# Attention with a mixture of experts: one key block turned on TensorE, Wv loaded by units, early steps spaced

**Profiler page.** How to read it: one execution, slowest core, us unless ns; L and a number is a source line. 1 busy time by engine, 2 the same in 40 slices (tenths; PEclk the granted TensorE clock), 3 DMA queues, 4 the chain that set the end, 5 groups by cost and what they waited for, 6 DMA issues and landing times.

```text
span 1284.8 us, 18844 instructions; the slowest of 8 cores (1262.2 to 1284.8 us)
## 1 busy us (share of the span) xinstructions
PE 1137.4 (89%) x6360; PEld 579.4 (45%) x6360; DVE 580.6 (45%) x1276; ACT 464.2 (36%) x899; POOL 265.7 (21%) x439
## 2 busy tenths in 40 slices
PE   4978998789988989998875779799999999989896
PEld 1555763334433434443322324344665556655432
DVE  3556355256656656576573754411111111101386
ACT  1345435134444544546353535412322223222200
POOL 4310111010121022121130032250112221221241
PEclk9899999899999999999896989899999999999989
DMA  9865546657786786977789796498299999999988
GB/s 176 198 195 114 125 116 110 104 111 136 144 166 159 129 183 156 204 161 182 146 161 167 117 135 117 78 184 149 55 223 227 220 233 220 226 235 204 293 284 328
DMA packets 248028, 220.74 MB, mean 172 GB/s; under 512 B 186868, under 2 KB 193140, under 8 KB 247928
## 3 DMA queue, kind: packets, MB, share of 16 engines
q0 software_dynamic: 51888, 124.83, 45.2%
q1 hardware_dynamic: 196040, 94.65, 35.2%
HBM read 174.35 MB, written 47.19 MB: 172 GB/s over the span
## 4 chain that ended last, share of the span: by engine, by line
PE 52%; DMA 16%; DVE 12%; ACT 9%; issue 7%; SPq 2%; POOL 1%; DVEq 0%; another core or an unknown queue 0%; ACTq 0%; POOLq 0%
PE po L1186 10%; PE sp L1163 9%; PE po L643 9%; PE sp L828 7%; PE sp L580 6%; DMA PT<-P 5%; DMA gb<-Y,lohi 5%; PE po L522 4%; DVE per_unit L598 3%; PE po L704 3%; ACT P L610 2%; DMA WKT<-wkt 2%; DVE O L656 2%; SPq L289 1%; PE sp L992 1%
## 5 line engine op out<-in xcount | busy, mean ns | idle before, releaser
L643 PE MATMUL po<-XN,PT 128*128 128x512 bf16 x1064 | 253.9, 393 | 53.0 <-DMA PT<-P 38.0
L580 PE MATMUL sp<-XT,QT 128*128 128x512 bf16 x1064 | 243.7, 381 | 10.8 <-DMA XT<-XN 6.9
L643 PEld LDWEIGHTS po<-XN,PT 128*128 128x128 bf16 x1064 | 105.6, 101 | 193.7 <-issue 81.5
L580 PEld LDWEIGHTS sp<-XT,QT 128*128 128x128 bf16 x1064 | 102.2, 98 | 133.6 <-issue 17.3
L1199 DVE COPY ys<-po 128x1024 f32<-128x1024 f32 x35 | 42.9, 1225 | 222.6 <-PE po L1186 222.6
L828 PE MATMUL sp<-QT,WGU 128*128 128x512 bf16 x512 | 114.6, 384 | 8.4 <-DVE HB L843 8.4
L656 DVE SCALAR_TENSOR_TENSOR O<-O,per_unit,po 128x512 f32<-128x512 f32 x112 | 80.6, 742 | 52.3 <-PE po L643 50.0
L608 ACT ACTIVATE per_unit<-nm,s_q 128x1 f32<-128x1 f32 x72 | 21.2, 295 | 225.2 <-DVE nm L605 98.4
L1170 ACT ACTIVATE hT<-sp 128x640 bf16<-128x640 f32 x64 | 44.9, 704 | 115.2 <-PE sp L1163 111.4
L598 DVE TENSOR_REDUCE per_unit<-sp 128x1 f32<-128x1024 f32 (+1 forms) x72 | 83.5, 1160 | 2.0 <-DVE sp L596 0.5
L610 ACT ACTIVATE P<-sp,per_unit 128x1024 bf16<-128x1024 f32 (+1 forms) x72 | 76.8, 1067 | 14.3 <-DMA QT<-P 3.7
(11 more groups left out here) (162 smaller groups left out, 1368.8 us busy)
## 6 DMA issues: line engine op xcount, KB each, us to landing
Y<-ys SPq DMA_DIRECT2D x40, 512.0 KB, 8.2
O<-xkv POOLq DMA_DIRECT2D x68, 256.0 KB, 6.6
xs<-xkv POOLq DMA_DIRECT2D x56, 256.0 KB
xn<-G SPq DMA_DIRECT2D x8, 1280.0 KB, 19.6
xr<-xkv POOLq DMA_DIRECT2D x16, 512.0 KB, 4.8
W<-w1p POOLq DMA_DIRECT2D x32, 256.0 KB, 15.9
W<-w2p POOLq DMA_DIRECT2D x32, 256.0 KB, 17.9
SW<-w1p POOLq DMA_DIRECT2D x32, 256.0 KB, 22.8
```

Source lines behind the costliest of these rows:

```text
L580: fn = lambda e, d=d, h=h: e.matmul(sp[j][:, h * 512:h * 512 + 512], QT[:, d * 2048 + t * 128:d * 2048 + t * 128 + 128], xt_of(kb)[:, h * ...
L643: fn = lambda e, c=c, h=h, i=i: e.matmul(ring[i], PT[p][:, c * 128:c * 128 + 128], xn_at(kb, c)[:, h * 512:h * 512 + 512], start=(c == 0), ...
```

**Old kernel.**

| what | value |
| --- | --- |
| median of 3 runs | 1275.22 us (1270.7 to 1277.96) |
| profiled execution, its own time | 1286.34 us |
| its span, slowest core | 1284.8 us (others from 1262.2) |
| TensorE matmul busy | 1137.4 us, 89% |
| VectorE, ScalarE busy | 580.6 us, 464.2 us |
| the eight pieces of Wv issued | 191.4 to 220.2 us |
| their time to landing, median | 8.1 us |
| block 7's eight DMA transposes issued | 705.4 to 738.7 us |

**Task.**

```python
x = x + attn(layernorm(x), W, b)     # q, k, v = x@W + b; softmax(q k^T / 32, causal) v
h = layernorm(x)
routed = sum over the top 2 of 8 experts e: p_e * (silu(h @ w1[e]) @ w2[e])
shared = sigmoid(h @ sgw) * ((silu(h @ gate) * (h @ up)) @ down)
x = x + routed + shared
```

**Patch.** Three things. Block 7's eight tiles are turned by TensorE (a transpose with an identity matrix, evicted by ScalarE) in units 68 and 69, four in each, and not by the DMA queue; the identity is loaded in unit 67 into the place of block 5's turned keys. Each of the eight pieces of Wv waits on the DMA-issuing engine for the scores of its own unit, 9 to 16. The statistics and norms of query tiles 2 and 3 move from ahead of the first projection into it, the steps behind the units are 5, 7, 7, ... where they were 9, 9, 5, ..., and the third projection moves from unit 2 to unit 3.

```diff
+    def norm_steps(jobs):
+        out_ = []
+        for i in range(len(jobs) + 1):
+            out_ += [lambda i=i: ln_stats(jobs[i])] if i < len(jobs) else []
+            out_ += [lambda i=i: ln_norm(jobs[i - 1], False)] if i > 0 else []
+        return out_
...
+    ident1, d_ident = at("ident1", 128, BF16, 131072), slots("ident", 1)[0]
...
-    def pe_turn(jb, b, free):
-        PE.wait(jb["normed"], k_id0, free)
+    def pe_turn(jb, b, free, unit=ident0, k_unit=k_id0):
+        PE.wait(jb["normed"], k_unit, free)
...
         jb["turned"] = ACT.do(lambda e: e.activation(
-            out=jb["xt"], in_=bank_bf[b].rearrange("p (d n) -> p d n", d=8), func=AF.Identity), k)
+            out=jb["xt"], in_=bank_bf[b].rearrange("p (d n) -> p d n", d=8), func=AF.Identity), k,
+            *[f() for f in jb["xt_free"]])
...
-    for jb in second[3:]:
-        ln_stats(jb)
-        ln_norm(jb, True)
...
-    def project(p):
+    def project(p, between={}):
...
             toks.append(ring_free[i])
+            if d2 in between:
+                between[d2]()
...
-    project_at = [1, 2, 4, 5, 6, 7, 8]
+    project_at = [1, 3, 4, 5, 6, 7, 8]
...
-    project(0)
+    project(0, {1: lambda: ln_stats(own[2]), 2: lambda: ln_norm(own[2], True),
+                3: lambda: ln_stats(own[3]), 4: lambda: ln_norm(own[3], True)})
...
             av(x - 2)
+
+        if x == first_of_block[NKB - 2] + 1:
+            k_id1 = SP.dma(lambda e: e.dma_start(out=ident1[:], in_=idenh), d_ident, block_done[NKB - 3])
+        for j in {68: [0, 1, 2, 3], 69: [4, 5, 6, 7]}.get(x, []):
+            i = ring_n[0] % 3
+            ring_n[0] += 1
+            ring_free[i] = pe_turn(kv[NKB - 1, j], 4 + i, ring_free[i], ident1, k_id1)
         if x < 16 and x in project_at:
             project(project_at.index(x) + 1)
...
         if 9 <= x < 17:
             w = slice((x - 9) * 1024, (x - 8) * 1024)
+            POOL.wait(qk_tok[x])
             k_wv[0] = POOL.dma(lambda e, w=w: e.dma_start(out=WV[:, w], in_=wvh[:, w]), d_wv, proj_done[7])
...
             if kb == 0:
-                n = 9 if x < 2 else 5
+                n = 7 if x else 5
                 for s in first_steps[:n]:
...
                 if x == l and kb == NKB - 3:
-                    steps = ln_steps([kv[NKB - 1, j] for j in range(8)])
+                    steps = norm_steps([kv[NKB - 1, j] for j in range(8)])
```

More of the change, by code:

```diff
@@ L401, in build_program @@
     bank_bf = [v.bitcast(BF16) for v in bank]
-    def pe_turn(jb, b, free):
-        PE.wait(jb["normed"], k_id0, free)
+    def pe_turn(jb, b, free, unit=ident0, k_unit=k_id0):
+        PE.wait(jb["normed"], k_unit, free)
         for d in range(8):
             fn = lambda e, d=d: e.transpose(bank_bf[b][:, d * 128:d * 128 + 128],
-                                            jb["xn"][:, d * 128:d * 128 + 128], ident0[:])
+                                            jb["xn"][:, d * 128:d * 128 + 128], unit[:])
             if d < 7:
@@ L850, in build_program @@
     first_steps = ln_steps([own[t] for t in range(4, NT)])
[L851 to L854, removed]
-    project_at = [1, 2, 4, 5, 6, 7, 8]
+    last_steps = norm_steps([kv[1, j] for j in range(8)])
+    project_at = [1, 3, 4, 5, 6, 7, 8]
     steps = []
@@ L981, in build_program @@
     ident = at("ident", 128, BF16, 208896)
-    d_xn, d_ident = slots("xn", 2)
+    d_xn = slots("xn", 1)[0]
     def load_rows(queue, ex, *after):
```

**After the run.** The edit saved 0.8% of the run time.

The changed kernel took 1265.78 us (median of 20 runs) beside 1275.49 us for the kernel before in the same session. The ratio is 0.992, with a 95% interval of 0.9901 to 0.9939: 0.8% faster, about 10 us. Ratios here leave out slow executions, most of them with one die at a lower granted clock; the medians hold all executions. One reason stands in that trace: on its slowest core, core 3, TensorE stood 9.80 us ahead of 699.49 us for one DMA transpose of probabilities, a wait that no other core has there.

What follows compares the result with a forecast made beforehand. Up to about 800 us the kernel is attention, paced by TensorE except where it waits for short in-order steps. 5 + 10 - 4 = 11 us off 1275.2 gave about 1264 us, range 1250 to 1277.

Steps and rivals of the forecast that it cites:

- 5 us back in the first units: 60 to 120 us: projection evictions stood behind query-tile statistics; 5 of 12 idle us return, as later units take the moved steps.
- 10 us back at Wv: 210 to 240 us: one piece per unit spreads the loads over roughly twice the time; 10 us back of 11.6 idle.
- 4 us lost at block 7: Units 68 and 69: eight ScalarE evictions, at most 10 us, and turns awaiting the last norm; partly existing waits, 4 us lost.
- case for a slower kernel: Block 7 holds TensorE about 11 us, transposes near 220 us stay slow, later projections slip: 1283 us; slower by over 0.5%, 0.11.
- part of the loss falls into waits that TensorE had anyway: Block 7: part of the turning's cost falls into waits TensorE already had, so only 4 us counted lost.
- Early savings reach the end: Savings in attention should carry to the kernel's end, since the expert stage behind it is as long as before; no separate size.

**Why the prediction was right, and where it was not.**

The forecast was 1264 us, from three terms: 5 us back in the first units, 10 us back at Wv, 4 us lost at block 7. The kernel took 1265.78 us. The three parts, run alone, measured 5.4 us and 10.3 us back and 5.5 us lost. Each of these is known to about 4 us either way, so that the forecast came within 2 us is partly luck; that all three signs and the order of the sizes were right is not. The forecast's case for a slower kernel, 1283 us, does not follow from its own terms: 11 us lost at block 7 and nothing won elsewhere would be 1286 us.

**Main cause: Wv held piece by piece.** With this edit alone the kernel took 0.9919 of the time before (0.9888 to 0.995), about 10 us less, which is as much as the whole change. Before, the eight loads of Wv were issued within 29 us, and six of them in one burst of 2.6 us in every core, while the probabilities of each unit were being turned by DMA. One such transpose took 14.43 us in the chain of waits of core 3, TensorE stood 7.73 us for it, and in 210 to 240 us it was idle for 11.6 us. With the loads spread over 55 us (52 to 57 us by core) TensorE's wait for these transposes in that part fell from 11 to 15 us a core to 5 to 9 us, and the stretch from the last projection to the first product with Wv fell from 100.2 to 91.6 us. The forecast of "10 us back, not more, because the bytes stay" holds: DMA was still at a share of 0.83 in 210 to 240 us of core 3, and short waits stay. The burst is what the forecast did not name: it wrote of eight pieces loading over that time. The Trainium skill, "Trainium Kernel Development and Optimization", section Key Constraints, says that DMAs issued by different engines run on the same 16 DMA engines and interleave; the trace agrees: the longest of SyncE's transposes of probabilities in this part took 14.4 to 18.0 us in the eight cores before, and 7.8 to 10.5 us with GpSimd's loads of Wv held (of those whose landing the traces show; in one core of the second none does).

**The first units.** The forecast was that evictions of a projection come late since statistics of query tiles stand ahead of them on VectorE, and that 5 of 12 idle us return. With the early steps spaced and nothing else changed (those norms inside the first projection, 5, 7, 7 steps behind the units, the third projection one unit later) the kernel took 0.9958 of the time (0.9924 to 0.9993), 5.4 us less. The projection's wait for its evictions fell from 6.6 to 1.4 us, and a wait of some 4 us for the eviction of a product stayed. Which of the three moves gave it was not split.

**Block 7: the size was about right, its reason was wrong.** The forecast let TensorE wait, ahead of the last four tiles, for the last norm. With the turning alone the kernel took 1.0043 of the time (1.0013 to 1.0072), 5.5 us more. But the large wait stands at the second of the eight tiles: 6 to 9 us in every core, for a PSUM bank. The turned tiles and the products share three banks; the product of unit 66 takes two and the first turned tile the third, so the second needs a bank that VectorE must first empty. That eviction stands on VectorE behind the norm steps of the unit before (with the norms two units earlier this wait fell to 1.2 to 2.5 us). Ahead of the last four the waits are 2 to 3 us, again for such an eviction. As matmuls run in the order written, the next unit's scores wait too: the stretch up to block 7's first scores grew from 424.9 to 435.1 us when the turning was added to the other two parts. Some of it returns: with the other two parts alone the product between block 7's two sets of scores waits 4.3 us for VectorE's eviction in every core, and then takes 6.1 to 6.5 us where 3.6 us is usual; with the turning neither is seen, and from the first to the last of these scores it is 8.7 instead of 15.6 us. So the forecast's remark that part of the loss falls into waits that TensorE had anyway was right. The relief of the DMA queue is small beside this: in 660 to 770 us of core 0 TensorE waited 2.6 us for a query tile's transpose without the turning and 0.6 us with it.

The Trainium skill, "VectorE: DVE Perf Modes", section Rules for kernel authors, advises TensorE for a 128 by 128 transpose where a PSUM destination will do. Here the eight transposes of a tile are cheap, 0.61 us together, yet the turning made the kernel slower, so this case does not bear the rule out: the rule looks at the transpose, and the largest new wait here, 6 to 9 us, was for a PSUM bank.

**Early savings reach the end.** This was forecast, and it was in doubt, since from the first product with Wv to block 7's first scores the changed kernel needed 435.1 us where the kernel before needed 428.5. With the spaced steps and Wv held, but block 7 left with the DMA queue, the kernel took 0.9872 of the time (0.9821 to 0.9922), and that stretch was 424.9 us; the growth belongs to the turning. It is 10 us or more rather than 7: the 428.5 us are of a long execution, three kernels without the turning needed 424.0 to 424.9 us, and the turning alone 440.3 us.

**What stays open.** The cost of the turning was not split into the late eviction and the eight evictions of the turned tiles themselves. Norms two units earlier took most of the wait at the second tile away and opened waits of about 6 and 4 us ahead of it, and the time got no better (0.9956, 0.9917 to 0.9994). Turning the tiles one place later, behind the next scores, put their evictions behind more norm steps on ScalarE, with 17.5 us of waits, and the kernel took 1.0051 of the time (1.0016 to 1.0086). A turning with banks of its own was not tried. Up to the last product with Wv the traces of single executions put the cost between 2.4 us (the whole change beside the same kernel without the turning) and 7.7 us (the turning alone beside the spaced steps alone, less the 5.5 us that those won up to the last projection), so its size rests on the timed runs of the turning alone; inside the whole change it is not clear of noise, since the two intervals, 0.9901 to 0.9939 and 0.9821 to 0.9922, overlap.

**What to carry to other kernels.**

Look for a bulk load that is issued as soon as its buffer is free, though its first use is far off, and look at the times of its issues one by one: pieces that are written down one per unit can still go out in a burst, if something ahead of them in that queue was held. Here each piece was tied to its unit, and the short transfers that the units wait for were delayed far less. Before work is moved to the busiest engine, list which buffer each new instruction must get back, from which engine, and what stands ahead of that release in that engine's order; here that wait was 6 to 9 us, and the instructions themselves took 0.6 to 1 us a tile. And price the parts of a change one by one: here two parts together gave about 16 us, and the third alone cost about 5.

**What the runs showed of the hardware.**

A wait of TensorE can cost more than its length. After the 7.73 us ahead of 234.09 us in the kernel before, the next 16 matmuls took 5.47 us where the same group takes 3.61 us elsewhere, and the granted clock over 230 to 240 us was 0.66; the engine had been running at 1.00, the 2.4 GHz level, in the 10 us before. After the changed kernel's 2.90 us wait at the same place the group took 5.30 us, while after a wait of 1.82 us shortly before it took 3.61 us. So on this core the changed kernel still pays a surcharge of 1.7 to 1.9 us at the wait that it shortened. The length of the wait alone does not decide: in the kernel before, the group after a wait of 3.87 us at 738.09 us of core 3 took 3.61 us, and on core 0 the group after one of 1.99 us, at 219.59 us, took 5.30 us.

Over all eight cores part of what Wv brought is this surcharge. Between 200 and 300 us, 14 groups behind a wait for a transpose took 5.0 us or more in the kernel before, and 5 with Wv held alone. Nine groups at about 1.8 us are some 2 us a core (an estimate from these counts) of the 8.6 us by which the stretch to the first product with Wv became shorter.
